# Feed-forward weights fetched and split beside the output projection; the experts' low weight parts on VectorE, inner blocks written whole and rounded by ScalarE

**Trace summary.** How to read it: one execution, slowest core, us unless ns; L and a number is a source line. 1 busy time by engine, 2 the same in 40 slices (tenths; PEclk the granted TensorE clock), 3 DMA queues, 4 the chain that set the end, 5 groups by cost and what they waited for, 6 DMA issues and landing times. The chain is left out here.

```text
span 3465.1 us, 48788 instructions
## 1 busy us (share of the span) xinstructions
PE 2595.6 (75%) x16078; PEld 1953.8 (56%) x16078; DVE 2112.6 (61%) x4167; ACT 1250.9 (36%) x2611; POOL 683.0 (20%) x935
## 2 busy tenths in 40 slices
PE   6975968888869497862888387879697796976364
PEld 4843445555558276762888266447574475745363
DVE  4757368888864676542666366775556754643464
ACT  0411258788822043211222033457123472211231
POOL 1021012222220012106222301210102210100543
PEclk7988989999979788965999688999899998985686
DMA  1011032332210001013221101000100001000432
GB/s 33 1 55 69 0 83 65 71 76 51 50 58 1 15 1 34 0 61 137 87 79 55 59 4 43 19 13 1 33 1 19 1 2 57 1 7 25 141 125 61
DMA packets 77247, 146.44 MB, mean 42 GB/s; under 512 B 13969, under 2 KB 46729, under 8 KB 75657
## 3 DMA queue, kind: packets, MB, share of 16 engines
q1 hardware_dynamic: 72457, 131.51, 12.5%
q0 software_dynamic: 4608, 12.59, 1.2%
HBM read 83.18 MB, written 27.26 MB: 32 GB/s over the span
## 5 line engine op out<-in xcount | busy, mean ns | idle before, releaser
L1365 DVE TENSOR_REDUCE neg<-ps 128x1 f32<-128x1024 f32 x256 | 312.8, 1222 | 95.7 <-PE ps L1256 89.1
L299 PE MATMUL ps<-w2h,hh 128*128 128x256 f32 x896 | 273.9, 306 | 90.4 <-DVE hl L293 63.5
L299 PE MATMUL ps<-xh,w1h 128*128 128x512 f32 (+2 forms) x704 | 257.8, 366 | 83.5 <-ACT hw L2676 28.1
L1317 ACT ACTIVATE x_rows<-ps,neg 128x1024 f32<-128x1024 f32 x256 | 286.0, 1117 | 41.3 <-DVE neg L1365 39.2
L300 PE MATMUL ps<-w2l,hh 128*128 128x256 f32 x896 | 263.6, 294 | 0.0
L301 PE MATMUL ps<-w2h,hl 128*128 128x256 f32 x896 | 263.0, 294 | 0.0
L300 PE MATMUL ps<-xl,w1h 128*128 128x512 f32 (+2 forms) x704 | 251.3, 357 | 0.0
L301 PE MATMUL ps<-xh,w1l 128*128 128x512 f32 (+2 forms) x704 | 250.1, 355 | 0.0
L299 PEld LDWEIGHTS ps<-w2h,hh 128*128 128x128 f32 x896 | 183.1, 204 | 104.5 <-issue 97.1
L293 DVE TENSOR_TENSOR hl<-hw,hh 128x320 fp32r<-128x320 f32 (+3 forms) x304 | 223.0, 734 | 10.4
L1256 PE MATMUL ps<-kst,qst 128*128 128x512 f32 x512 | 190.3, 453 | 52.2 <-ACT x_rows L1317 27.5
(11 more groups left out here) (356 smaller groups left out, 5932.1 us busy)
## 6 DMA issues: line engine op xcount, KB each, us to landing
qst<-q_high SPq DMA_DIRECT2D x128, 64.0 KB, 2.0
qst<-QT SPq DMA_DIRECT2D x128, 64.0 KB, 2.0
kst<-x_rows SPq DMA_DIRECT2D x64, 128.0 KB, 2.4
kst<-KT SPq DMA_DIRECT2D x64, 128.0 KB, 2.4
w1s<-in_L_ffn_c_fc SPq DMA_DIRECT2D x8, 1024.0 KB, 6.1
w2s<-in_L_ffn_c_proj SPq DMA_DIRECT2D x8, 1024.0 KB, 8.6
w1s<-in_L_ffn_w SPq DMA_DIRECT2D x8, 1024.0 KB, 6.8
w2s<-in_L_ffn_w SPq DMA_DIRECT2D x8, 1024.0 KB, 9.6
```

Of the source, the lines that this page charges most:

```text
L299: pe.matmul(out, lh, rh, start=start, stop=False)
L1317: act.activation(pr[:, n % 3, :], k.ps[:, 2 * (n % 2):2 * (n % 2) + 2, :].rearrange("p a n -> p (a n)"), ACT.Exp, bias=neg[:, n % 2:n % 2 ...
L1365: dve.tensor_reduce(neg[:, n % 2:n % 2 + 1], k.ps[:, 2 * (n % 2):2 * (n % 2) + 2, :], AX.XY, ALU.max, negate=True).then_inc(max_done, 1)
```

**Timings so far.**

| | before |
|---|---|
| time, median of 3 runs | 3469.09 us (3469.07 to 3475.32) |
| profiled execution's own time | 3466.95 us |
| its span, granted TensorE clock | 3465.1 us, 0.863 |
| PE / DVE / ACT / POOL busy | 2595.6 / 2112.6 / 1250.9 / 683.0 us |
| experts of layer 1 (1615 to 1930 us): PE / DVE / ACT / POOL busy | 260.7 / 200.9 / 89.9 / 88.6 us |
| experts of layer 3 (3230 to 3432 us): PE / DVE / ACT / POOL busy | 119.5 / 121.0 / 60.4 / 84.9 us |

**Computes.**

```python
def dense(x_out):                       # layer 1, twice
    h = gelu(_ln(x_out, ln3_g, ln3_b) @ li2_w + li2_b)
    return x_out + h @ li3_w + li3_b

def gated(x):                           # layer 2, twice
    h = shift_token(x)
    h = (h - mu) / jnp.sqrt(var + 1e-05) * lg + lb
    a, g = jnp.split(h @ w1 + b1, 2, axis=-1)
    return x + (a * gelu(g)) @ w2 + b2

def experts(disp):                      # layers 1 and 3; e is one of 8 experts
    h = act(jnp.einsum('ecm,emh->ech', disp, w1) + b1)
    return jnp.einsum('ech,ehm->ecm', h, w2) + b2
```

**Patch.** A new class `FfnWeights` holds a pass's weight tiles. Its fetches are issued in the output projection ahead of the pass, where ScalarE makes the high parts in pieces after row tile 6 and VectorE the low parts after row tile 7. In the dense passes the statistics of the rows (`bn_stats`) are taken there too, and the last bias is added there by GpSimd in place of a copy; the gated passes keep that addition in the pass. In the experts GpSimd has no work left: VectorE makes the low parts of the weights, all eight pieces before the output tiles in layer 3, spread between the output tiles in layer 1. ScalarE computes each inner block's activation twice from PSUM, once whole into the buffer and once rounded into `hh`, and VectorE's rounding copy is gone. The output projection of the cross-attention (`out_project`) gets the same additions as `out_project_turned`, and its ScalarE and VectorE loops are unrolled; the gated passes put `xT` into the attention's output tile `O`, now free.

```diff
-def row_norms(dve, step, src, norm, first, n):
+def row_norms(dve, step, src, norm, first, n, counted=False):
     tmp = norm[:, :, first:first + n]
     stats = tmp[:, 0:6, :]
     mean, rstd, var, dif, nw = (tmp[:, 6 + j, :] for j in range(5))
     before = step.n
-    for u in range(n):
-        ins = dve.bn_stats(stats[:, :, u], src[:, first + u, :])
-
-    step(ins)
+    if not counted:
+        for u in range(n):
+            ins = dve.bn_stats(stats[:, :, u], src[:, first + u, :])
+
+        step(ins)
...
+class FfnWeights:
+
+
+
+    def __init__(self, sb, w1, w2, b2row):
+        self.w1, self.w2, self.b2row, F = w1, w2, b2row, w2.shape[0]
+        self.full, self.rest = F // P, F % P
+        NB = self.full + (self.rest > 0)
+        self.w1s, self.w1h, self.w1l = (sb(n, [P, KD, w1.shape[1]], t)
+                                        for n, t in (("w1s", F32), ("w1h", F32R), ("w1l", F32R)))
+        self.w2s, self.w2h, self.w2l = (sb(n, [P, NB, D], t) for n, t in (("w2s", F32), ("w2h", F32R), ("w2l", F32R)))
+        self.b2s = sb("b2s", [P, D])
+        half = self.full // 2
+        self.pieces = [(self.w1s, self.w1h, self.w1l, slice(0, P), c) for c in range(KD)]
+        self.pieces += [(self.w2s, self.w2h, self.w2l, slice(0, P), c) for c in (slice(0, half), slice(half, self.full))]
+        if self.rest:
+            self.pieces.append((self.w2s, self.w2h, self.w2l, slice(0, self.rest), self.full))
+
+    def fetch(self, sp, bias_fetched, fetched):
+        sp.dma_start(self.b2s[:, :], self.b2row.to_broadcast([P, D])).then_inc(bias_fetched, 16)
+        sp.dma_start(self.w1s[:, :, :], self.w1.rearrange("(c p) f -> p c f", p=P)).then_inc(fetched, 16)
+        sp.dma_start(self.w2s[:, 0:self.full, :],
+                     self.w2[0:self.full * P, :].rearrange("(c p) f -> p c f", p=P)).then_inc(fetched, 16)
+        if self.rest:
+            sp.dma_start(self.w2s[0:self.rest, self.full, :], self.w2[self.full * P:, :]).then_inc(fetched, 16)
+
+    def high(self, act, t, fetched, made):
+
+        n = t - 6
+        if n == 0:
+            act.wait_ge(fetched, after(16 * (2 + (self.rest > 0))))
+        if 0 <= n < len(self.pieces):
+            raw, high, _, p, c = self.pieces[n]
+            act.activation(high[p, c, :], raw[p, c, :], ACT.Copy).then_inc(made, 1)
+
+    def low(self, dve, t, made):
+        n = t - 7
+        if 0 <= n < len(self.pieces):
+            raw, high, low, p, c = self.pieces[n]
+            dve.wait_ge(made, after(n + 1))
+            low_part(dve, low[p, c, :], raw[p, c, :], high[p, c, :])
...
+def ffn(nc, k, src, acc, weights, gain, b1, norm, glu=False, meanwhile=None, halves=None, room=None):
...
-                sp.dma_start(w1s[:, :, :], w1.rearrange("(c p) f -> p c f", p=P)).then_inc(w1_loaded, 16)
                 if shifted:
                     sp.wait_ge(edge_zeroed, after(1))
                     sp.wait_ge(stats_sent, after(1))
                     move_stats(sp, edge, stats_moved)
-                sp.dma_start(w2s[:, 0:full, :],
-                             w2[0:full * P, :].rearrange("(c p) f -> p c f", p=P)).then_inc(w2_loaded, 16)
-                if rest:
-                    sp.dma_start(w2s[0:rest, full, :], w2[full * P:F, :]).then_inc(w2_loaded, 16)
-                sp.dma_start(b2s[:, :], b2row.to_broadcast([P, D])).then_inc(w2_loaded, 16)
                 if meanwhile:
...
-                    pe.wait_ge(w2_split, after(NW - 1))
-                pe.wait_ge(w1_split, after(1))
...
-                act.wait_ge(w1_loaded, after(16))
-                act.activation(w1h[:, :, :], w1s[:, :, :], ACT.Copy).then_inc(w_high, 1)
...
-                act.wait_ge(w2_loaded, after(w2_all))
-                for p, c in w2_places:
-                    act.activation(w2h[p, c, :], w2s[p, c, :], ACT.Copy).then_inc(w_high, 1)
...
-                def split_w1():
-                    dve.wait_ge(w_high, after(1))
-                    low_part(dve, w1l[:, :, :], w1s[:, :, :], w1h[:, :, :]).then_inc(w1_split, 1)
-                    split_x(0)
-
+                step = Chain(dve, norm_step)
                 if shifted:
-                    step = Chain(dve, norm_step)
                     shifted_norms(dve, step, halves, edge, norm, stats_sent, stats_moved)
                     dve.scalar_tensor_tensor(out=pad[0:1, :], in0=norm[0:1, 0, 0, 0:T:TB], scalar=-1.0,
                                              in1=norm[0:1, 3, 0, 0:T:TB], op0=ALU.mult, op1=ALU.mult).then_inc(pad_made, 1)
-                    normalise(0)
-                    split_w1()
                 else:
-                    first_group(dve, norm_step, xn, src, norm, turned, normed, split_w1)
+                    row_norms(dve, step, src, norm, 0, T, counted=True)
+                normalise(0)
+                split_x(0)
                 each_group(dve, body, shifted)
...
-                for n, (p, c) in enumerate(w2_places):
-                    pool.wait_ge(w_high, after(n + 2))
-                    low_part(pool, w2l[p, c, :], w2s[p, c, :], w2h[p, c, :]).then_inc(w2_split, 1)
-
-                with pool.Fori(0, T) as t:
-                    if acc is src:
-
+
+                if acc is src:
+                    with pool.Fori(0, T) as t:
                         pool.wait_ge(normed, after(t + 1))
-                    pool.tensor_tensor(acc[:, t, :], acc[:, t, :], b2s[:, :], ALU.add).then_inc(bias_added, 1)
+                        pool.tensor_tensor(acc[:, t, :], acc[:, t, :], b2s[:, :], ALU.add).then_inc(bias_added, 1)
...
+def out_project_turned(nc, k, OT, w, brow, add_to, ahead, also=None, meanwhile=None, halves=None, norm=None):
...
+                ahead.fetch(sp, bias_fetched, fetched)
+                sp.wait_ge(bias_fetched, after(16))
...
+                    pool.wait_ge(bias_fetched, after(16))
                     for t in range(T):
-                        pool.tensor_copy(also[:, t, :], add_to[:, t, :]).then_inc(kept, 1)
+                        pool.tensor_tensor(also[:, t, :], add_to[:, t, :], ahead.b2s[:, :], ALU.add).then_inc(kept, 1)
+
+            @block.scalar
+            def _(act):
+                for t in range(T):
+                    act.wait_ge(y_ready, after(t + 1))
+                    ahead.high(act, t, fetched, high_made)
...
+                    ahead.low(dve, t, high_made)
                     if also is not None:
                         dve.wait_ge(y_added, after(t + 1))
                         dve.tensor_tensor(also[:, t, :], also[:, t, :], add_to[:, t, :], ALU.add)
+                        dve.bn_stats(norm[:, 0:6, t], add_to[:, t, :])
...
+    EARLY = NP if NU <= 3 else 2
...
                         bias = 0.0 if b1 is None else b1[:, bass.ds(n * NB + j, 1)]
-                        act.activation(hw[:, m % RING, :], k.ps[:, 2 + m % BANKS, 0:CN],
-                                       ACT.Gelu if b1 is None else ACT.Relu, bias=bias).then_inc(h_done, 1)
+
+                        if m == 0:
+                            act.wait_ge(y_ready, after(NU * n))
+                        at = m // NB * CN
+                        for h in (hw[:, m % RING, :], hh[:, j, at:at + CN]):
+                            ins = act.activation(h, k.ps[:, 2 + m % BANKS, 0:CN],
+                                                 ACT.Gelu if b1 is None else ACT.Relu, bias=bias)
+                        ins.then_inc(h_done, 1)
                         if m < NP and not last:
                             if m == 0:
-
-
                                 act.wait_ge(w_loaded[1 - e], after(32 * (i + 1 + e)))
-                                act.wait_ge(y_ready, after(NU * n))
                             high_piece(m, 1 - e)
                 act.wait_ge(w_loaded[0], after(32))
                 for q in range(NP):
                     high_piece(q, 0)
                 each_expert(act, body)
-
-            @block.gpsimd
-            def _(pool):
-                def low_pieces(n, e):
-                    for q, (w, a, b) in enumerate(pieces):
-                        pool.wait_ge(w_high, after(NP * n + (q + 1)))
-                        low_part(pool, low[e][w][:, a, b], raw[e][w][:, a, b], high[e][w][:, a, b]).then_inc(w_low, 1)
-
-                low_pieces(0, 0)
-                each_expert(pool, lambda i, e, n, last: None if last else low_pieces(n + 1, 1 - e))
             @block.vector
             def _(dve):
...
                     dve.wait_ge(x_high, after(n + 1))
                     low_part(dve, xl[:, :, :], xT[:, :, :], xh[:, :, :]).then_inc(x_split, 1)
+                def low_pieces(n, e, some):
+                    for q in some:
+                        w, a, b = pieces[q]
+                        dve.wait_ge(w_high, after(NP * n + (q + 1)))
+                        low_part(dve, low[e][w][:, a, b], raw[e][w][:, a, b], high[e][w][:, a, b]).then_inc(w_low, 1)
+
                 def body(i, e, n, last):
                     dve.wait_ge(y_ready, after(NU * n))
```

(113 more changed lines are left out.)

4 lines of the change are left out of this document (1 added, 3 removed).

**Forecast.** VectorE's splitting was taken to hold back the experts' inner blocks, with ScalarE the limit after the change. Gains of 42, 21 and 22 us sum to 85 us, less 8 us: 3392 us, range 3360 to 3428 us.

**Effect.** The kernel now needs 3.1% less time.

| | before | after |
|---|---|---|
| median | 3469.08 us | 3364.67 us (3361.37 to 3369.72, 4 runs) |
| ratio | | 0.9692, 95% interval 0.9676 to 0.9707 |
| span of the profiled execution, granted clock | 3465.1 us, 0.863 | 3362.6 us, 0.877 |

A forecast was written before the change was run, and what follows sets the result against it.

The forecast's parts named there:

- GpSimd slows VectorE: Experts of layer 1: while GpSimd makes low parts, a VectorE subtraction takes 1.45 us against 0.49 us later in the expert.
- ScalarE becomes the pace: Experts' inner blocks: with GpSimd idle and rounding gone, ScalarE limits, not VectorE; 16.7 us an expert in layer 1.
- Layer 1's experts: Inner blocks fall from about 23 us to 16.7 us of ScalarE work; about 6 us an expert, 42 us over seven.
- Layer 3's experts: 8 x (0.70 + 0.52) is 9.8 us where about 14 us pass; some 3 us an expert, 21 us over seven.
- Dense passes: The 6.66 us wait and some 3 us of weight splitting go, the projection gives back about 4 us; 6 us each.
- Gated passes: 5 us gained in each gated pass, where the statistics' transfers stay on the path.
- The 8 us taken off: Whole kernel: 8 us deducted from the 85 us sum for longer first splits and unrolled code.

**Why the prediction was right.**

**The forecast was faster, 3392 us in a range of 3360 to 3428; it came out at 3364.67 us.** 104 us were gained where 77 were forecast, and the excess lies mostly in the experts of layer 3.

**The main cause.** In the experts, GpSimd's subtractions of weights had held VectorE back. With all low parts on VectorE and GpSimd idle, the experts' stages became 73 us shorter by the traces, of 102.5 us in all. With the experts alone put back as before, the kernel took 3442.7 us, 78 us more than after. What makes the gain is the emptying of GpSimd, as four kernels show. They have all else equal, but for ScalarE's first activation of an expert, which does not wait for the output tiles ahead of it in the upper left kernel and does in the others:

| | rounding copy on VectorE | rounded by a second activation |
|---|---|---|
| low weight parts on GpSimd | 3442.7 us | 3385.5 us |
| low weight parts on VectorE | 3332.9 us | 3364.7 us (the kernel after) |

Emptying GpSimd is worth 110 us with the copy on VectorE and about 21 us without it (the 3385.5 us stand for runs from 3377.9 to 3390.4). The second activation is worth 57 us as long as GpSimd works, because it takes from VectorE one of two stretched instructions for each block; with GpSimd idle it costs 32 us. So in the experts the move of the low parts alone gives more than both parts together: the two cure the same ill, and the second activation brings a price of its own. A part of the dense passes' gain has the same cause, as is shown below.

**GpSimd slows VectorE: right, and shown by itself.** The step rested on a subtraction of 1.45 us beside GpSimd and 0.49 us without it. With GpSimd subtracting tiles of its own that nobody waits for, the kernel with the copy on VectorE went from 3332.9 to 3458.6 us; a copy that takes 0.29 us alone took 1.2 to 1.4 us and a subtraction that takes 0.43 us took 1.5, both about as long as one piece of GpSimd (11.19 us for eight, 1.40 each), whatever their own length. The Trainium skill says, in "SBUF — State Buffer", Who interferes with whom, that VectorE and GpSimd share one pair of ports as an exclusive lock and that the loser is blocked for the other's whole instruction, for casts in a two-port mode and, where the GpSimd instruction reads SBUF, for VectorE instructions with two SBUF inputs alike. The trace agrees: both kinds of instruction take the length of GpSimd's piece and not a multiple of their own.

**ScalarE becomes the pace: right in layer 3, half right in layer 1.** The forecast took 0.35 us for an activation and 0.52 us for a weight piece, 1.22 us for a block of layer 3; the trace after shows 1.25 us, and VectorE waiting 125.5 us in all for ScalarE's `hh`. In layer 1 ScalarE sets the pace while it makes weight pieces (1.17 us a block); the last five blocks come every 0.88 us. That is how far apart all blocks come when the second activation is taken away and ScalarE waits for TensorE, so there TensorE is the pace. What the forecast did not draw from this: the second activation itself then costs time. Its 0.37 us a block make 3 us in eight blocks, and an expert of layer 3 takes 18.8 us with it and 15.5 us without it; in layer 1 it is 33.4 against 31.2 us.

**Layer 1's experts: 42 us forecast, 36.5 measured.** One expert went from 38.9 to 33.4 us, 5.5 us less, near the 6 us of the sum. That is partly luck. The sum put the inner blocks at 16.7 us of ScalarE's work, with an estimated 0.39 us for an activation of 320 columns; 17.4 us were measured in the expert that starts at 1656.17 us, but with activations of 0.32 to 0.33 us, with a table load of 1.28 us on ScalarE (in every second expert) and with the last blocks at TensorE's pace, both of which the sum left out.

**Layer 3's experts: 21 us forecast, 36.8 measured; this term was mis-sized.** Three us an expert were taken, and one gave 5.0 us (23.8 to 18.8). From ScalarE's first activation to the first product of the output tiles it was 14.4 us and is 10.3, so the forecast's own numbers (14 less 9.8) gave 4.2 and it took 3. The output tiles gave the other 0.9 us (9.35 to 8.41 us, from their first product to the next expert's first activation): before, TensorE stood idle 8.93 us ahead of them and was granted 0.71 of its clock over them (0.78 over the expert); after, it stood idle 2.98 us and was granted 0.81 (0.91 over the expert). The same 256-column products take 0.41 us each, at the lower clock, for the first 5.3 us before and for the first 2.9 us after, and 0.28 us, at the higher one, from there on. With a shorter wait the clock came back sooner, which the sum left out.

**Dense passes: 6 us each forecast, 8.9 and 8.0 measured from the projection's first fetch to the next stage's, with the parts differently spread.** Nothing was won ahead of the first product: from the first fetch of the projection to it 49.0 us passed before and 49.1 after. The pass itself reaches it 2.2 us sooner; of the weight splitting, for which the forecast took some 3 us, only about 1 us had been on the path (from VectorE's normalising to its work on the turned rows 4.7 us passed before and 3.7 after), as the rest ran while the rows were turned. But the projection became 2.7 us longer, as VectorE took statistics and four weight pieces of 1.2 us, and as GpSimd's copy of 5.54 us for 16 rows became an addition of 13.66 us, beside which VectorE's bias addition took 0.61 instead of 0.41 us.

The gain is all in the first group, whose inner blocks fell from 25.2 to 16.0 us; the forecast took only the one wait of 6.66 us for it. VectorE no longer works there on the norms of the later rows while TensorE waits. Before, in the first of the two passes, it took 4.0 us for their statistics and then 10.9 us for 18 short instructions, 15 of which lasted 0.64 to 0.71 us, all beside GpSimd's sixteen bias additions. After, the same 18 instructions, now for all rows and with GpSimd idle, take 3.2 us ahead of the first product. The bias additions and one of the 18, before:

```profile
1016.32 11.11 POOL L602 TENSOR_TENSOR base_rows<-base_rows,b2s 128x256 f32 x16
```

```profile
1021.32 0.66 DVE L189 TENSOR_TENSOR norm<-norm 128x12 f32<-128x12 f32 x1
```

The same instruction after:

```profile
1004.91 0.17 DVE L190 TENSOR_TENSOR norm<-norm 128x16 f32<-128x16 f32 x1
```

So GpSimd had held VectorE back in the dense passes as well (the second shows the same rows), by about 7.7 us in each: an estimate, 10.9 less 3.2. What each of the moved parts gives by itself was not tried.

**Gated passes: 5 us each forecast, 3.0 and 3.4 measured.** The first product comes 5.3 us earlier (59.3 to 54.0 us after the projection's first fetch), as forecast. About 3 us of it lie ahead of VectorE's first work on the transferred statistics, for which it waited 7.45 us before and 4.60 after, which fits that no fetch of weights is issued ahead of them any more, but was not tried apart; the forecast had left that wait as it was. The splitting of `w1`, 2.98 us, is gone too, and the first subtraction on the turned rows, which took 3.78 us beside GpSimd's splitting of `w2`, takes 1.23. But about 1 us is lost again in the first group (20.5 to 21.5 us, at a granted clock of 0.92 and then 0.87) and 1.2 us after it, where no cause shows. GpSimd's bias additions, which stood behind the splitting of `w2` before, now start with the first normalised row, and that has a price in the very opening. VectorE's eight normalisations of the first group, before and then after:

```profile
2488.25 2.12 DVE L538 TENSOR_SCALAR xn<-y_rows,norm 128x128 f32<-128x128 f32 x8
```

```profile
2425.44 3.44 DVE L563 TENSOR_SCALAR xn<-y_rows,norm 128x128 f32<-128x128 f32 x8
```

GpSimd at that time, after:

```profile
2426.23 1.58 POOL L619 TENSOR_TENSOR y_rows<-y_rows,b2s 128x256 f32 x2 [10.03 <-DVE xn L563]
2428.07 0.72 POOL L619 TENSOR_TENSOR y_rows<-y_rows,b2s 128x256 f32 x1 [0.26 <-DVE xn L563]
```

The normalisations are 1.3 us longer beside these additions, which fits the blocking in the experts; it was not tried apart.

**The 8 us taken off** for longer first splits and unrolled code did not show as such a loss. From the first fetch to the first store of rows the experts of layer 1 took 56.9 us and take 53.0, those of layer 3 42.0 and 34.4. The unrolled projections with no dense pass behind them lie in stretches that together became 1.5 us shorter.

**What to carry to other kernels.**

Look in the timeline for instructions of one shape with two durations, and ask what GpSimd does in the long ones: here GpSimd's 1.4 us pieces set the length of VectorE instructions of 0.3 to 0.4 us, and giving VectorE the work as well made the whole faster. When a change has two cures for one ill, time each alone: rounding in a second activation was worth 57 us beside a busy GpSimd and cost 32 us beside an idle one. Before a second engine gets work, sum up its time for a block (here 0.88 us, then 1.25) against TensorE's and VectorE's, as it may become the pace.

**What the runs showed of the hardware that was not expected.**

GpSimd's work that nobody waits for cost 126 us of 3333. The price of the blocking is counted by instructions, not by columns: a copy of 0.29 us and a subtraction of 0.43 us came out at 1.2 to 1.5 us, and in the dense pass an instruction of 12 columns came out at 0.66 us beside GpSimd's additions of 0.69 us. It does not touch every VectorE instruction: in the projection, beside GpSimd's additions, the addition of a PSUM tile and the statistics of a row took 0.42 us, as they do without it. Two short VectorE instructions for each block thus lose about twice what one does, which fits that removing one of them was worth 57 us beside GpSimd though it takes 0.29 us alone.
